# Local attention of a six-layer transformer on one core: from 128 tokens x 8 heads a step, token-major, to 512 tokens x 2 heads a step, feature-major

## The edit

A step (now a unit) takes 512 tokens and two heads; there are again 64 a layer and 384 in all, spread over six steps. q and k are projected with features on the partitions, so they need no transposes. The partner half of the rotary is fetched by four DMAs inside SBUF, multiplied by its table on GpSimd, and added to the own half by one VectorE operation. The squares are summed by eight small matmuls; the inverse root is made on ScalarE by Ln, Exp and Square and on VectorE by one Newton step of two operations; eight DMAs then spread its rows over 64 partitions each (`spread_norms`). v is projected for 128 tokens and 8 heads by three fp32r products, and one or two DMAs shift it by a window. A column of ones beside v gives the softmax sums. The output projection is one product of 512 columns a unit. The first attention's result is stored to DRAM after that stage and is loaded again at the end, and weights are loaded and split during the feed-forward net before.

```diff
...
-        x1 = sb(ctx, "x1", [128, B, S])
-        xres = sb(ctx, "xres", [128, B + 1, S])
+        keep = nc.dram_tensor("x1_keep", (D, B, S), F32).ap()
...
+                sp.wait_ge(a_done, B + 1)
+                sp.dma_start(keep, x1[:, :, :]).then_inc(keep_out, 16)
+                sp.wait_ge(keep_out, 16)
...
-        w_qkv = sb(part, "w_qkv", [128, 3 * INNER])
-        w_qk_hi = sb(part, "w_qk_hi", [128, 2 * INNER], F32R)
-        w_qk_lo = sb(part, "w_qk_lo", [128, 2 * INNER], F32R)
+        stage = sb(part, "stage", [128, 3 * INNER])
+        w_hi = sb(part, "w_hi", [128, 3 * INNER], F32R)
+        w_lo = sb(part, "w_lo", [128, 3 * INNER], F32R)
...
+        rope_base = sb(part, "rope_base", [128, 4, S])
+        rope = sb(part, "rope", [128, 2, 2, S])
+        xs_hi = sb(part, "xs_hi", [128, 2, S], F32R)
+        xs_lo = sb(part, "xs_lo", [128, 2, S], F32R)
+        swapped = sb(part, "swapped", [128, 2, 2, S])
...
+        band = sb(part, "band", [128, 256], BF16)
...
+        sq = xn[:, 4:6, :]
+        rnb = stage[:, 0:4 * S].rearrange("p (k q t) -> p k q t", k=2, q=2)
...
+                sp.wait_ge(part_ready, 11)
+
+                def swap_halves(l, n):
+                    k = n % 2
+                    sp.wait_ge(raw_ready, l * U + n + 1)
+                    if n >= 2:
+                        sp.wait_ge(z_ready, l * U + n)
+                    for a in range(4):
+                        to, at = 32 * a, 32 * (a ^ 1)
+                        sp.dma_start(swapped[to:to + 32, k, :, :], raw[at:at + 32, k, :, :]).then_inc(swap_in[k], 16)
+
+                def spread_norms(l, n):
+                    k = n % 2
+                    sp.wait_ge(rnx_ready, l * U + n + 1)
+                    if n >= 2:
+                        sp.wait_ge(qk_ready, l * U + n)
+                    for t in range(4):
+                        q, half = t // 2, t % 2
+                        for h in range(2):
+                            row = 32 * t + 16 * h
+                            sp.dma_start(rnb[64 * h:64 * h + 64, k, q, 256 * half:256 * half + 256],
+                                         rnx[row:row + 1, k, :].unsqueeze(1).broadcast_to([1, 64, 256])).then_inc(rnb_in[k], 16)
+
+                def shift_values(l, g):
+                    hf, j = g // 4 % 2, g % 4
+                    sp.wait_ge(v_read, l * U + g + 1)
+                    sp.dma_start(v_sh[32:128, hf, j, :, :], v_in[0:96, hf, j, :, :]).then_inc(vb_in[hf], 16)
+                    if j:
+                        sp.dma_start(v_sh[0:32, hf, j, :, :], v_in[96:128, hf, j - 1, :, :]).then_inc(vb_in[hf], 16)
...
-
+                    sp.wait_ge(qk_ready, l * U + 1)
+                    sp.dma_start(stage[:, :], wqkv[l, :, :]).then_inc(w_in, 16)
+                    sp.wait_ge(wo_done, l * B + 1)
...
+                    for h in range(2):
+                        for f in range(4):
...
+                        if s == 0:
+                            shift_values(l, 0)
+                        if in_layer(s):
+                            swap_halves(l, s)
+                        if in_layer(s - 1):
+                            spread_norms(l, s - 1)
+                        if in_layer(s + 1):
+                            shift_values(l, s + 1)
+                sp.wait_ge(pv_done, LAYERS * U)
+                sp.dma_start(kept[:, :, :], keep).then_inc(keep_in, 16)
...
                     sp.wait_ge(fin, b + 1)
-                    sp.dma_start(outT[:, b, :], x1[:, b, :]).then_inc(out_done, 16)
...
+                def other_part(l, n):
+                    k = n % 2
+                    if n % PAIRS == 3 and n < U - PAIRS:
+                        pool.wait_ge(xs_parts_ready, (l * B + n // PAIRS + 1) * 2 + 2)
+                    elif n == 0:
+                        pool.wait_ge(xs_parts_ready, l * B * 2 + 2)
+                    pool.wait_ge(swap_in[k], (l * (U // 2) + n // 2 + 1) * SWAP_IN)
+                    for q in range(2):
+                        x = swapped[:, k, q, :]
+                        pool.tensor_tensor(x, x, rope[:, q, 1, :], ALU.mult).then_inc(other_ready, 1)
...
+                def keep_raw(l, n):
+                    k = n % 2
+                    act.wait_ge(qk_done, l * U + n + 1)
+                    if n >= 2:
+                        act.wait_ge(swap_in[k], (l * (U // 2) + n // 2) * SWAP_IN)
+                    act.activation(raw[:, k, :, :], qk_psum[:, :, :], ACT.Copy).then_inc(raw_ready, 1)
+
+                def squares(l, n):
+                    act.wait_ge(raw_ready, l * U + n + 1)
+                    if n:
+                        act.wait_ge(ss_done, l * U + n)
+                    act.activation(sq, raw[:, n % 2, :, :], ACT.Square).then_inc(sq_ready, 1)
...
+                def copy_values(l, g):
+                    hf, j = g // 4 % 2, g % 4
+                    act.wait_ge(v_done, l * U + g + 1)
+                    act.activation(v_in[:, hf, j, :, 0:WD], t_psum[:, :].rearrange("p (h d) -> p h d", d=WD), ACT.Copy).then_inc(v_read, 1)
...
-                    act.wait_ge(attn_done, (l + 1) * (B * T) + 1)
...
+                    for s in range(U + LAG):
...
+                            ln_copy(act, xres, 0, True)
+                        if in_layer(s):
+                            keep_raw(l, s)
+                        if in_layer(s - 4):
+                            copy_ot(l, s - 4)
+                        if in_layer(s - 1):
+                            root_of(l, s - 1, 0)
+                            root_of(l, s - 1, 1)
+                        if in_layer(s - 3):
+                            copy_pt(l, s - 3)
+                        if in_layer(s - 1):
+                            root_of(l, s - 1, 2)
+                        if in_layer(s):
+                            squares(l, s)
+                        if in_layer(s + 1):
+                            copy_values(l, s + 1)
+                        if s % PAIRS == 1 and s < U - PAIRS:
+                            high_part(l, s // PAIRS + 1)
...
+                def project(l, n):
+                    b, hp = n // PAIRS, n % PAIRS
+                    k = b % 2
+                    if n:
+                        pe.wait_ge(own_ready, l * U + n)
                     for q in range(2):
-                        for c in range(4):
-                            to = s_psum[:, c // 2, 256 + 128 * (c % 2):384 + 128 * (c % 2)] if q else t_psum[:, 128 * c:128 * c + 128]
-                            ins = nc.tensor.transpose(to, qkn[:, i % 2, q, 128 * c:128 * c + 128], ident[:, :])
-                        ins.then_inc(t_done, 1)
-
...
+                def project_values(l, g):
+                    b, hf, j = g // PAIRS, g // 4 % 2, g % 4
...
+                        pe.wait_ge(xs_parts_ready, (l * B + b) * 2 + 2)
+                    if g >= 4:
+                        pe.wait_ge(pt_read, l * U + g - 3)
+                    elif g:
+                        pe.wait_ge(v_read, l * U + g)
+                    hi, lo = (x[:, k, 128 * j:128 * j + 128] for x in (xs_hi, xs_lo))
+                    nc.tensor.matmul(t_psum[:, :], hi, w_hi[:, col:col + HALF * WD], start=True, stop=False)
+                    nc.tensor.matmul(t_psum[:, :], hi, w_lo[:, col:col + HALF * WD], start=False, stop=False)
+                    nc.tensor.matmul(t_psum[:, :], lo, w_hi[:, col:col + HALF * WD], start=False, stop=True).then_inc(v_done, 1)
...
+                def sum_squares(l, n):
+                    pe.wait_ge(sq_ready, l * U + n + 1)
+                    if n >= 3:
+                        pe.wait_ge(o_ready, l * U + n - 2)
+                    elif n:
+                        pe.wait_ge(u_ready, l * U + n)
+                    for bank in range(2):
+                        for t in range(4):
+                            at = 256 * (t % 2) + 128 * bank
+                            ins = nc.tensor.matmul(ov_psum[32 * t:32 * t + 32, bank, 384:S], head_ones[:, :],
+                                                   sq[:, t // 2, at:at + 128], start=True, stop=True)
+                    ins.then_inc(ss_done, 1)
...
+                def scores(l, n):
+                    pe.wait_ge(qk_ready, l * U + n + 2)
...
+                def values(l, n):
+                    hp = n % PAIRS
...
+                    if n + 2 < U:
+                        pe.wait_ge(u_ready, l * U + n + 3)
+                    if n % 4 == 0:
+                        pe.wait_ge(vb_in[hf], (l * B + n // PAIRS + 1) * VB_IN)
                     alone(pe)
-                    r = slice(64 * par, 64 * par + 64)
-                    for c in range(4):
-                        for w in range(4):
-                            ins = nc.tensor.matmul(ov_psum[32 * w:32 * w + 32, par, 64 * c:64 * c + 64],
-                                                   pT[r, i % 2, 128 * c + 32 * w:128 * c + 32 * w + 32],
-                                                   v_t[r, i % 4, w, 64 * c:64 * c + 64], start=True, stop=True)
```

(251 more changed lines are left out.)

415 lines of the change are left out of this document (175 added, 240 removed).

## The computation

```python
def attn_layer(x, Wqkv, qs, ksc, Wo):
    b, n, _ = x.shape
    qkv = x @ Wqkv                       # (8, 512, 128) @ (128, 3072)
    q, k, v = jnp.split(qkv, 3, -1)
    q, k, v = (sh(q), sh(k), sh(v))      # 16 heads of 64
    q = l2norm(q) * qs
    k = l2norm(k) * ksc
    freqs, scale = rotary_tables(n)
    cos, sin = (jnp.cos(freqs), jnp.sin(freqs))
    q = q * cos * scale + rotate_half(q) * sin * scale
    inv = 1.0 / scale
    k = k * cos * inv + rotate_half(k) * sin * inv
    out = local_attention(q, k, v)       # softmax over 2 x 32 keys
    return out.transpose(0, 2, 1, 3).reshape(b, n, INNER) @ Wo

for i in range(DEPTH):                   # 6
    x = attn_layer(shift_tokens(x), Wqkv[i], q_scale[i], k_scale[i], Wo[i]) + x
    x = ffn_layer(shift_tokens(x), ln_g[i], ln_b[i], W1[i], b1[i], W2[i], b2[i]) + x
```

## The kernel as it stood

| what | before |
|---|---|
| time, median of 3 runs | 4762.54 us (4759.64 to 4767.74) |
| profiled execution | 4756.43 us, span 4754.4 us |
| TensorE matmul busy | 4399.8 us (93%) |
| VectorE busy | 3708.3 us (78%) |
| ScalarE busy | 3033.4 us (64%) |
| GpSimd busy | 2729.1 us (57%) |
| chain that ended last | PE 49%, issue 17%, POOL 9%, DVE 8%, ACT 4% |
| DMA queue that the kernel issues to | 25.29 MB in 8832 packets |

### Its profile

One profiled execution on the slowest core, in us unless ns is written; L12 is line 12 of the kernel. 1 busy time (PEld: TensorE's weight loads), 2 busy tenths in 40 slices (PEclk: granted clock), 3 DMA queues, 4 the chain that ended last, 5 costly groups with the idle time before them and its releaser, 6 DMA issues.

```text
span 4754.4 us, 172350 instructions
## 1 busy us (share of the span) xinstructions
PE 4399.8 (93%) x72592; PEld 2966.4 (62%) x72592; DVE 3708.3 (78%) x5024; ACT 3033.4 (64%) x5271; POOL 2729.1 (57%) x1682
## 2 busy tenths in 40 slices
PE   4889859999889999899999899999899998899998
PEld 1444337777557777367776377775477774577773
DVE  4666458888778888678888588887688887688886
ACT  2566646666656666566666566666566666576674
POOL 2222037777357777167776277774377772577770
PEclk6899979999999999999999999999999999999999
DMA  0000000000000000000000000000000000000000
GB/s 25 2 3 3 2 29 3 3 3 3 24 7 3 3 3 3 29 3 3 3 3 11 21 3 3 3 3 25 6 3 3 3 3 24 7 3 3 3 3 18
DMA packets 9590, 36.43 MB, mean 8 GB/s; under 512 B 2048, under 2 KB 4480, under 8 KB 7936
## 3 DMA queue, kind: packets, MB, share of 16 engines
q1 hardware_dynamic: 8832, 25.29, 1.5%
HBM read 22.80 MB, written 2.10 MB: 5 GB/s over the span
## 4 chain that ended last, share of the span: by engine, by line
PE 49%; issue 17%; POOL 9%; DVE 8%; ACT 4%; POOLq 0%; DVEq 0%; ACTq 0%
PE pj_psum L1049 7%; PE s_psum L1073 6%; PE ow_psum L1113 6%; PE t_psum L1059 4%; PE ov_psum L1095 4%; PE pj_psum L1040 3%; POOL rots L913 3%; DVE qkn L1226 3%; PE s_psum L1059 3%; POOL rn L919 3%; PE pj_psum L1042 2%; PE pj_psum L1041 2%; PE t_psum L1082 2%; PE pj_psum L1161 2%; DVE den L1232 2%
## 5 line engine op out<-in xcount | busy, mean ns | idle before, releaser
L913 POOL TENSOR_TENSOR rots<-rota,rotb 128x1024 f32<-128x1024 f32 x384 | 909.8, 2369 | 877.4 <-DVE rotb L1206 877.4
L919 POOL TENSOR_TENSOR rn<-ssm,power 128x16 f32<-128x16 f32 x384 | 1127.3, 2936 | 32.0
L930 ACT ACTIVATE xn<-pj_psum 128x512 f32<-128x512 f32 x768 | 451.7, 589 | 834.3 <-PE pj_psum L1042 834.2
L1049 PE MATMUL pj_psum<-w_qkv,xs 128*64 128x256 f32 x6144 | 834.2, 393 | 6.8 <-ACT xn L930 6.8
L1049 PEld LDWEIGHTS pj_psum<-w_qkv,xs 128*64 128x64 f32 x6144 | 375.6, 137 | 254.5 <-issue 126.7
L1202 DVE TENSOR_TENSOR rota<-xn,rope 128x1024 f32<-128x1024 f32 x384 | 467.8, 1218 | 80.4 <-ACT xn L930 79.2
L1226 DVE TENSOR_TENSOR qkn<-rots,rn 128x1024 f32<-128x1024 f32 x384 | 487.1, 1268 | 19.2 <-POOL rn L919 18.7
L1232 DVE TENSOR_REDUCE den<-pe_ 128x8 f32<-128x512 f32 x384 | 263.4, 686 | 297.9 <-ACT pe_ L949 297.9
L1210 DVE TENSOR_REDUCE ss<-xn 128x16 f32<-128x1024 f32 x384 | 463.1, 1206 | 6.3 <-ACT xn L935 6.3
L1095 PEld LDWEIGHTS ov_psum<-v_t,pT 64*32 64x32 f32 x24576 | 350.1, 107 | 157.4 <-issue 156.5
L930 ACT ACTIVATE v_t<-pj_psum 128x512 f32<-128x512 f32 x768 | 433.9, 595 | 13.6 <-PE pj_psum L1049 13.6
(11 more groups left out here) (140 smaller groups left out, 8666.0 us busy)
## 6 DMA issues: line engine op xcount, KB each, us to landing
w_qkv<-in_w_qkv SPq DMA_DIRECT2D x6, 1536.0 KB, 6.5
rope<-in_win_rope SPq DMA_DIRECT2D x6, 512.0 KB, 7.4
w_o<-in_w_o SPq DMA_DIRECT2D x6, 512.0 KB, 7.6
x<-in_x_t SPq DMA_DIRECT2D x1, 2048.0 KB, 7.8
out_t<-x SPq DMA_DIRECT2D x8, 256.0 KB, 2.0
w<-in_w SPq DMA_DIRECT2D x6, 341.0 KB, 3.1
w<-in_w SPq DMA_DIRECT2D x6, 192.0 KB, 3.2
scale_bc<-in_qk_scale SPq DMA_DIRECT2D x6, 128.0 KB, 7.9
```

The lines of the kernel that those rows point to most:

```text
L913: pool.tensor_tensor(flat(rots[:, k, :, :]), flat(rota[:, k, :, :]), flat(rotb[:, k, :, :]), ALU.add).then_inc(rots_ready, 1)
L919: pool.tensor_tensor(rn[:, k, :], ssm[:, :], power[:, :], ALU.pow).then_inc(rn_ready, 1)
L930: act.activation(dst, pj_psum[:, q % 2, :], ACT.Copy).then_inc(proj_read, 1)
L1049: ins = nc.tensor.matmul(pj_psum[64 * par:64 * par + 64, q % 2, to:to + 256], xs[:, at:at + 64], cols, start=True, stop=True)
```

## Measured

New time over old: 1.6357, so slower.

The change takes 7787.76 us (median of 4 runs, 7773.82 to 7797.6) against 4761.09 us (4752.54 to 4767.74): ratio 1.6357, 95% interval 1.6318 to 1.6395. The profiled execution spans 7780.7 us. The direction was forecast; the size was not: +3027 us instead of about +430.

What follows compares the result with a forecast made beforehand. The loop of spreading DMAs and VectorE's fixed order was to bound the kernel: 9.8 us a unit against 8.7, 384 x 1.1 = +420 us, some 20 for storing and tables, a little back from weights: 5190 us, range 4600 to 5650.

Steps and rivals of the forecast that it cites:

- The work of the engines: Per unit after the change: TensorE under 7 us, VectorE about 7; before, TensorE, busy 99 of 100 us, set the pace.
- The loop: Spread by DMA, then VectorE's normalise, own product, add and Newton: 10.1 us a unit, taken as 9.8, against 8.7 before.
- The landing: In the spread of the inverse norms, the eighth DMA lands some 2.0 us after its issue starts.
- The issues: Eight spreading issues on SyncE, about 0.47 us apart: the eighth starts 3.3 us after the first.
- The sum: Spread 5.3 us, VectorE 4.6, semaphores 0.2: loop 10.1, taken as 9.8; 384 x 1.1 = +420 us, some 20 more.
- The way to the other side: Cheap, pipelined 64-row issues, spread landing after 3 us: loop under 8 us, about 4450 us in all; faster given 0.25.

## Review

### Why the direction was right and the size wrong

**The main cause.** Every unit sends its inverse norms by eight DMAs that each read one SBUF partition 64 times, and this transfer lies in a loop with VectorE: norms land, normalise, own product, add, Newton, next spread. The loop is 16.3 us a unit, where a step before took 8.7 us; the transfer is 10.9 us of it. With one of the eight DMAs, reading 64 different partitions, the kernel took 4424.55 us instead of 7787.76, and was faster than the one before (ratio 0.9309 [0.9274, 0.9343]). That kernel leaves out seven eighths of the norms and sends the rest to the wrong tokens, so it shows what the spread costs and is no kernel to use.

**The work of the engines: roughly right.** TensorE was said to set the old pace, busy 99 of 100 us, and to need under 7 us a unit after the change, VectorE about 7. In the run just named a unit took 7.7 us with TensorE busy 94% and VectorE 91% of the time, so about 7.2 and 7.0 us; TensorE's is slightly above what was said. That TensorE's share set the old pace was read from that share, and no run tests it.

**The loop: right.** It was said that the DMAs that spread the norms close a loop over VectorE's fixed order, and that nothing but the score maximum and the outputs fits beside them. With only the two Newton operations moved ahead of the own product and the add, and the same transfers, the kernel took 6542.24 us, 1246 us less, and the loop 13.4 us instead of 16.3. That would not be so if SyncE or the DMA engines had simply been full.

**The landing: the step that failed most.** The last DMA was said to land 2.0 us after its issue, the figure of a store of 256 KB whose source is spread over all partitions. It took 5.0 us. The source makes the difference: the same eight DMAs from 64 partitions landed in 2.0 us (6016.77 us in all), and half the bytes from one partition in 3.1 us (6471.98 us). A single DMA of 64 KB with no other of the spread ahead of it needed 4.2 us from one partition (4996.18 us in all) and 1.9 us from 64. The 2.3 us between them for 64 KB come to about 28 KB a microsecond from that one partition, an estimate that takes the transfer from 64 partitions as free. It is no limit for the spread as a whole: the eight DMAs, each from another partition, moved 512 KB in 10.9 us, 47 KB a microsecond, so they overlapped. The Trainium skill ("SBUF — State Buffer", section "Door 1: The DMA port swizzle") says that a DMA's rate depends on how many of SBUF's ports its partitions reach, and gives 27.6 GB/s for partitions 0 to 3, which share one port. The runs agree with this rule in size; none of them tells reading one port from reading one partition.

**The issues: mis-sized.** Eight issues were taken to start 0.47 us apart, 3.3 us to the eighth. They start 0.85 us apart, 6.0 us in all. The 0.47 was below the 0.52 of the row that it was taken from, and that row was only one distance: the next issue of the kernel before stood 0.60 us behind.

```profile
1332.97 0.42 SPq L868 DMA_DIRECT2D w<-in_w  x1
1333.57 0.33 SPq L869 DMA_DIRECT2D w<-in_w  x1
```

With the eight DMAs reading 64 partitions most issues are still 0.64 us apart, and in two units the eighth started 4.7 and 5.4 us after the first, so the larger part of the error is the cost of issues in a row on one queue. The rest came with the slow reads: three of the eight issues lasted 1.0 to 1.3 us, and with 64 partitions only one did (0.9 and 1.6 us in these units). Why an issue is held is not settled; it looks like a queue that fills, which no run measured by itself.

**The sum.** Of the 6.2 us by which the loop of 16.3 us exceeds the 10.1 that had been added up, the landing makes 3.0, the issues 2.7 and VectorE 0.5. The spread was put at 5.3 us and was 10.9; VectorE's part with semaphores at 4.8 and was 5.3, of which 0.6 is the second Newton operation: it was put at 0.43 us by its size and lasted 1.05 on average, since it reads two SBUF operands while GpSimd works. In the run with the two Newton operations moved ahead, GpSimd is idle there and it lasted 0.42. The Trainium skill ("SBUF — State Buffer", section "Who interferes with whom") says that a VectorE instruction with two SBUF inputs contends with a GpSimd instruction that reads SBUF. By that rule, the trace agrees here: GpSimd's products, which read SBUF, ran beside the operation of 1.05 us. The forecast took 9.8 us instead of these 10.1, because a quicker landing inside SBUF was hoped for; it was slower. The extra per unit was also multiplied by 384, but the pipeline fills and drains once a layer: a layer went from 681.9 to 1188.8 us, 506.9 more, that is 67 to 68 times the 7.5 us between 16.3 and 8.75, and six times that is 3041 us. Storing the first attention's result and making the tables was put at 20 us; the first layer started 8.5 us later.

**The lower clock: not what held the unit.** TensorE's granted clock fell to 0.71 in this stage, but its scores waited 2467.9 us for VectorE's `qk_t`, and one turn of the loop has no TensorE work in the chain that ended last. With one DMA of the eight, from one partition or from 64, the clock was 1.00 again.

**The way to the other side: its consequence held, its condition did not.** If issues of 64 rows are cheap and the spread lands after 3 us, TensorE and VectorE were said to set the pace, at about 4450 us. In the change the issues cost 6.0 us and the spread 10.9. With a landing of 1.9 us from 64 partitions and seven issues left out, the time was 4424.55 us. How a full spread could be had in that time was not tried, nor were its issues divided over two engines.

**What my own expectation missed.** One quick DMA of the eight, from 64 partitions, together with Newton moved ahead, took 5177.29 us, not the 4250 to 4450 that I expected. A second ring then held the unit: VectorE's outputs, TensorE's sums of squares, two transposes and the projection, ScalarE's copy and square, Newton, and VectorE's other work up to the next outputs. It took 9.1 us, and the unit 9.8 in the mean. With Newton back in its old place and nothing else changed, the kernel took the 4424.55 us. A fixed order that helps against one loop can close another.

### What to carry to other kernels

Before pricing a DMA by a row of another, look at its source and target: 64 copies of one partition's row took 4.2 us for 64 KB, where 64 partitions took 1.9. A broadcast inside SBUF that every unit needs, cut into many DMAs, costs the issues (0.64 us each here) and the landing in full if the consumer's engine cannot start the next one before it has used the last; write the loop down and add it up before the busy shares. Then check each reordering for the ring that it closes in the other engines' orders.

### What was unexpected of the hardware

- Reading one partition 64 times: 64 KB landed 4.2 us after a lone issue, against 1.9 us from 64 partitions; eight in a row landed 5.0 us after the last issue, against 2.0 us.
- Issues of SyncE in a row, for 64 rows each, mostly started 0.64 us apart, where two distances between small loads of the kernel before were 0.52 and 0.60. Behind slow reads three of eight lasted 1.0 to 1.3 us; from 64 partitions one of eight still lasted 0.9 or 1.6 us.
- A VectorE operation with two SBUF operands and 256 elements lasted 1.05 us beside GpSimd's products, which read SBUF, and 0.42 us without.
